# Two attention stages of a four-layer network: one order of work inside each is replaced by another

## The edit

Both stages get a loop of their own. The projections of group i+1 are issued at the head of TensorE's step i, before the values of group i, and the scores of group i+1 behind those values. `values` and the first attention's outputs get two buffers each. Queries and keys are laid out as two sequences on the two halves of the partitions (128 x 256) in place of 64 x 512, and the scores of a sequence read only its 64 partitions, without the zeros below them. In the first attention the query and key projections use banks 3 and 4, which the turned probabilities also use, and ScalarE does both exps of group i+1 before it copies the turned outputs of group i-1. The extra 33rd group of front and projections is gone in both.

```diff
+class EarlyProjections(Projections):
+
+    def __init__(self, K, jobs, banks):
+        super().__init__(K, jobs)
+        self.banks = banks
+
+    def close(self):
+        for c in (self.ready, *self.by.values()):
+            c.close(GROUPS)
+
+    def tensor(self, pe, i, free=None):
+        for j, (who, mm, _) in enumerate(self.jobs):
+            pe.wait_ge(self.by[who].sem, self.by[who].after(i - 1, self.idx[j]) if i else 0)
+            if free is not None:
+                free(pe, i, j)
+            self.K.settle(pe)
+            mm(pe, self.K.bank[self.banks[j]], i).then_inc(self.ready.sem, 1)
+
...
+def halves_product(pe, b, w, x):
+
+    for s in range(2):
+        ins = pe.matmul(b[C * s:C * s + C, 0:SEQ], w, x[0:C, s * SEQ:(s + 1) * SEQ], start=True, stop=True)
+    return ins
+
+def early_tail_stage(K, load, front, make):
+
+    nc = K.nc
+    with ExitStack() as ctx:
+        units, proj, tail, osb, scores = make(ctx)
+        ys = (tail.y, ctx.enter_context(nc.sbuf_tensor("out_other", [P, GT, C], F32)))
+        block = ctx.enter_context(nc.Block())
+        tail.stage()
+
+        @block.tensor
+        def _(pe):
+            def free(pe, n, j):
+                if j < 2:
+                    pe.wait_ge(units.tr.sem, units.tr.after(n - 1, 0))
+                else:
+                    pe.wait_ge(tail.mvd.sem, tail.mvd.after(n - 2, 0))
+
+            def late(i):
+                proj.moved(pe, min(i + 2, GROUPS - 1), 2)
+                pe.wait_ge(tail.mvd.sem, tail.mvd.after(i, 0))
+                tail.osb = osb[i % 2]
+                tail.tensor(pe, i)
+            pe.wait_ge(K.loaded[load], 16)
+            front.open_pe(pe)
+            units.open_pe(pe)
+            front.transpose(pe, 0, 7)
+            pe.wait_ge(front.xt_r.sem, front.xt_r.after(0, 1))
+            proj.tensor(pe, 0)
+            front.transpose(pe, 1, 7)
+            proj.wait_moved(pe, 0)
+            scores(pe, 0)
+            for i in range(GROUPS):
+                if i + 1 < GROUPS:
+                    pe.wait_ge(front.xt_r.sem, front.xt_r.after(i + 1, 1))
+                    proj.tensor(pe, i + 1, free if i else None)
+                for t in range(2):
+                    if i + 1 < GROUPS:
+                        proj.moved(pe, i + 1, t)
+                    units.pe_turn(pe, i, i, t)
+                if i + 2 < GROUPS:
+                    front.transpose(pe, i + 2, 7)
+                for t in range(2):
+                    units.pe_values(pe, i, i, t)
+                if i + 1 < GROUPS:
+                    proj.wait_moved(pe, i + 1)
+                    scores(pe, i + 1)
+                if i:
+                    late(i - 1)
+            late(GROUPS - 1)
+
+        @block.vector
+        def _(v):
+            v.wait_ge(K.loaded[load], 16)
+            units.open_vec(v)
+            tail.open_vec(v)
+            front.statistics(v, 0)
+            front.normalise(v, 0)
+            proj.move(v, "vec", 0)
+            front.statistics(v, 1)
+            front.normalise(v, 1)
+            steps = [[0] for _ in range(GROUPS)]
+
+            def maxima(n):
+                for s in range(2):
+                    units.vec_max(v, n, n, s, link(v, units.vec, n, steps[n], K))
+            def finish(i):
+                tail.y = ys[i % 2]
+                tail.vector(v, i)
+            maxima(0)
+            front.statistics(v, 2)
+            front.normalise(v, 2)
+            for i in range(GROUPS):
+                if i + 1 < GROUPS:
+                    proj.move(v, "vec", i + 1)
+                for t in range(2):
+                    units.vec_norm(v, i, i, t, link(v, units.vec, i, steps[i], K))
+                if i + 1 < GROUPS:
+                    maxima(i + 1)
+                if i + 3 < GROUPS:
+                    front.statistics(v, i + 3)
+                if i:
+                    finish(i - 1)
+                if i + 3 < GROUPS:
+                    front.normalise(v, i + 3)
+            finish(GROUPS - 1)
+
+        @block.scalar
+        def _(a):
+            def rows_in(n):
+                if n:
+                    a.wait_ge(proj.ready.sem, proj.ready.after(n - 1, len(proj.jobs)))
+                front.move(a, n, 7)
+            a.wait_ge(K.loaded[load], 16)
+            units.open_act(a)
+            rows_in(0)
+            proj.move(a, "act", 0)
+            rows_in(1)
+            for s in range(2):
+                units.act_exp(a, 0, 0, s)
+            for i in range(GROUPS):
+                if i + 1 < GROUPS:
+                    proj.move(a, "act", i + 1)
+                for t in range(2):
+                    units.act_move(a, i, i, t)
+                if i + 2 < GROUPS:
+                    rows_in(i + 2)
+                if False and i:
+                    tail.scalar(a, i - 1)
+                if i + 1 < GROUPS:
+                    for s in range(2):
+                        units.act_exp(a, i + 1, i + 1, s)
+                if not False and i:
+                    tail.scalar(a, i - 1)
+            tail.scalar(a, GROUPS - 1)
+
...
+def early_stage(K, load, front, make):
+
+    nc = K.nc
+    with ExitStack() as ctx:
+        units, proj = make(ctx)
+        block = ctx.enter_context(nc.Block())
+
+        @block.tensor
+        def _(pe):
+            pe.wait_ge(K.loaded[load], 16)
+            front.open_pe(pe)
+            units.open_pe(pe)
+            front.transpose(pe, 0, 7)
+            pe.wait_ge(front.xt_r.sem, front.xt_r.after(0, 1))
+            proj.tensor(pe, 0)
+            front.transpose(pe, 1, 7)
+            proj.wait_moved(pe, 0)
+            units.pe_scores(pe)
+            for i in range(GROUPS):
+                if i + 1 < GROUPS:
+                    pe.wait_ge(front.xt_r.sem, front.xt_r.after(i + 1, 1))
+                    proj.tensor(pe, i + 1)
+                if i + 2 < GROUPS:
+                    front.transpose(pe, i + 2, 7)
+                units.pe_values(pe, i)
+                if i + 1 < GROUPS:
+                    proj.wait_moved(pe, i + 1)
+                    units.pe_scores(pe)
+
+        @block.vector
+        def _(v):
+            v.wait_ge(K.loaded[load], 16)
+            units.open_vec(v)
+            front.statistics(v, 0)
+            front.normalise(v, 0)
+            proj.move(v, "vec", 0)
+            front.statistics(v, 1)
+            front.normalise(v, 1)
+            steps = [[0] for _ in range(GROUPS)]
+            units.vec_max(v, 0, link(v, units.vec, 0, steps[0], K))
+            front.statistics(v, 2)
+            for i in range(GROUPS):
+                if i + 1 < GROUPS:
+                    proj.move(v, "vec", i + 1)
+                if i + 2 < GROUPS:
+                    front.normalise(v, i + 2)
+                proj.wait_moved(v, i)
+                units.vec_sums(v, i, link(v, units.vec, i, steps[i], K))
+                if i + 3 < GROUPS:
+                    front.statistics(v, i + 3)
+                if i + 1 < GROUPS:
+                    units.vec_max(v, i + 1, link(v, units.vec, i + 1, steps[i + 1], K))
+                units.vec_add(v, i)
+
+        @block.scalar
+        def _(a):
+            def rows_in(n):
+                if n:
+                    a.wait_ge(proj.ready.sem, proj.ready.after(n - 1, len(proj.jobs)))
+                front.move(a, n, 7)
+            a.wait_ge(K.loaded[load], 16)
+            units.open_act(a)
+            rows_in(0)
+            proj.move(a, "act", 0)
+            rows_in(1)
+            units.act_exp(a, 0)
+            for i in range(GROUPS):
+                if i + 1 < GROUPS:
+                    proj.move(a, "act", i + 1)
+                if i + 2 < GROUPS:
+                    rows_in(i + 2)
+                if i + 1 < GROUPS:
+                    units.act_exp(a, i + 1)
+
...
@@ -1643,37 +1898,44 @@
     front = Front(K, "lnln", (1e-5, 1e-5), scale=K.W("a0_lnw")[:, 0:1], bias=K.W("a0_lnw")[:, 1:2])
 
     def make(ctx):
-        qT = ctx.enter_context(nc.sbuf_tensor("a0_qT", [P, NTOK], F32))
-        kT = ctx.enter_context(nc.sbuf_tensor("a0_kT", [P, NTOK], F32))
-        vt = values(ctx, nc, 1, C)
-        osb = ctx.enter_context(nc.sbuf_tensor("a0_o_sb", [P, GT, C], F32))
+        qT = ctx.enter_context(nc.sbuf_tensor("a0_qT", [P, SEQ], F32))
+        kT = ctx.enter_context(nc.sbuf_tensor("a0_kT", [P, SEQ], F32))
+        vt = [values(ctx, nc, 1, C) for _ in range(2)]
+        osb = [ctx.enter_context(nc.sbuf_tensor(f"a0_o_sb{n}", [P, GT, C], F32)) for n in range(2)]
         post = (1e-5, K.W("a0_g2"), K.W("a0_b2"), ctx.enter_context(nc.sbuf_tensor("a0_bn", [P, GT, 6], F32)),
                 ctx.enter_context(nc.sbuf_tensor("a0_mv", [P, GT, 2], F32)),
-                ctx.enter_context(nc.sbuf_tensor("a0_rstd", [P, GT], F32))[:, :], 
+                ctx.enter_context(nc.sbuf_tensor("a0_rstd", [P, GT], F32))[:, :],
                 ctx.enter_context(nc.sbuf_tensor("a0_work", [P, GT], F32))[:, :])
```

(158 more changed lines are left out.)

## The program it belongs to

```python
# first attention (h comes in normalised once already)
h = _layernorm(x, ln1_g, ln1_b)
qkv = h @ qkv_w + qkv_b
q, k, v = jnp.split(qkv, 3, axis=-1)
attn = jnp.einsum('bnc,bmc->bnm', q, k) + rel_bias
attn = jax.nn.softmax(attn, axis=-1) * scale
out = jnp.einsum('bnm,bmc->bnc', attn, v)
out = out @ proj_w + proj_b
out = _layernorm(out, ln2_g, ln2_b)
# last attention
s = (jnp.einsum('bnd,bmd->bnm', q, k) - (1.0 - mask) * 10000000000.0) * scale
s = jax.nn.softmax(s, axis=1)          # over the queries, not the keys
return jnp.einsum('bnm,bmd->bnd', s, v)
```

## The kernel as it stood

| | |
|---|---|
| median of three launches | 8866.99 us |
| the profiled execution, its own time | 8869.37 us |
| its span | 8867.5 us |
| TensorE matmuls busy | 7555.6 us (85%) |
| VectorE busy | 5637.7 us (64%) |
| ScalarE busy | 4245.7 us (48%) |
| GpSimd busy | 2646.1 us (30%) |
| first attention, about | 259 to 910 us of the span |
| last attention, about | 7490 to 7990 us of the span |

### Profiler output for the unedited kernel

One profiled execution on the slowest core, in us unless ns is written; L12 is line 12 of the kernel. 1 busy time (PEld: TensorE's weight loads), 2 busy tenths in 40 slices (PEclk: granted clock), 3 DMA queues, 4 the chain that ended last, 5 costly groups with the idle time before them and its releaser, 6 DMA issues. The chain is left out here.

```text
span 8867.5 us, 159289 instructions
## 1 busy us (share of the span) xinstructions
PE 7555.6 (85%) x55632; PEld 5366.9 (61%) x55632; DVE 5637.7 (64%) x15123; ACT 4245.7 (48%) x11820; POOL 2646.1 (30%) x3117
## 2 busy tenths in 40 slices
PE   1777899999999999999855999967778888769998
PEld 0455677767776666666533666644445555447776
DVE  1556677756665677777665666677767776554554
ACT  0222344456665777777611888834433333223443
POOL 5111455533443000000043555434432222002222
PEclk9766999999999999999955999978889999779999
DMA  1000000000000000000000000000000000000000
GB/s 29 1 1 1 1 1 1 1 1 2 2 2 13 2 2 2 2 2 2 1 0 1 2 2 2 2 1 1 1 1 1 1 1 1 1 1 1 1 1 20
DMA packets 22974, 23.54 MB, mean 3 GB/s; under 512 B 20784, under 2 KB 20912, under 8 KB 21808
## 3 DMA queue, kind: packets, MB, share of 16 engines
q1 hardware_dynamic: 18096, 13.09, 0.5%
q0 software_dynamic: 4096, 0.27, 0.1%
HBM read 9.16 MB, written 4.19 MB: 2 GB/s over the span
## 5 line engine op out<-in xcount | busy, mean ns | idle before, releaser
L1357 DVE TENSOR_REDUCE negmax<-bank 128x2 f32<-128x512 f32 (+4 forms) x2176 | 1145.9, 573 | 593.7 <-PE bank L1331 562.2
L1416 POOL TENSOR_TENSOR probs<-probs,rden 128x512 f32<-128x512 f32 (+2 forms) x1408 | 1047.2, 770 | 1391.9 <-DVE rden L1366 1091.5
L2546 PEld LDWEIGHTS bank<-weights,f_hidden 128*128 128x128 f32 x10240 | 1236.0, 192 | 296.8 <-issue 291.1
L2546 PE MATMUL bank<-weights,f_hidden 128*128 128x64 f32 x10240 | 1309.1, 275 | 0.0
L2604 ACT ACTIVATE f_hidden<-bank,weights 128x512 f32<-128x512 f32 x1032 | 653.2, 684 | 970.0 <-PE bank L2522 970.0
L1387 ACT ACTIVATE probs<-bank,negmax 128x128 f32<-128x128 f32 (+1 forms) x2560 | 1050.7, 436 | 120.9 <-DVE negmax L1357 115.6
L2522 PE MATMUL bank<-f_xT,weights 64*128 64x512 f32 x3624 | 994.6, 641 | 99.5 <-DVE f_hidden L2774 51.9
L1340 PE MATMUL bank<-weights,probs 128*128 128x128 f32 x6912 | 999.8, 277 | 18.9 <-POOL probs L1416 14.7
L1340 PEld LDWEIGHTS bank<-weights,probs 128*128 128x128 f32 x6912 | 779.5, 142 | 316.9 <-issue 234.6
L1404 ACT ACTIVATE probsT<-bank 128x512 f32<-128x512 f32 (+2 forms) x960 | 543.2, 566 | 842.8 <-PE bank L1340 840.4
L2644 POOL TENSOR_TENSOR f_sum<-f_sum,f_weighted 128x512 f32<-128x512 f32 x416 | 526.6, 1266 | 1222.4 <-DVE f_weighted L2765 1217.6
(11 more groups left out here) (335 smaller groups left out, 12783.2 us busy)
## 6 DMA issues: line engine op xcount, KB each, us to landing
out<-h SPq DMA_DIRECT2D x8, 512.0 KB, 6.7
turn_rows<-in_turns,ids POOLq DMA_INDIRECT x128, 2.3
weights<-in_image SPq DMA_DIRECT2D x1, 1296.0 KB, 8.3
weights<-in_image SPq DMA_DIRECT2D x1, 1284.5 KB, 14.6
weights<-in_image SPq DMA_DIRECT2D x1, 1240.0 KB, 9.0
masks_in<-in_masks SPq DMA_DIRECT2D x1, 960.0 KB, 4.8
weights<-in_image SPq DMA_DIRECT2D x1, 933.0 KB, 11.0
weights<-in_image SPq DMA_DIRECT2D x1, 714.5 KB, 6.3
```

The costliest lines, as they stand in the source:

```text
L1357: ins = v.tensor_reduce(self.nm[:, t % 4, k, r:r + n], b[:, c:c + n * w].rearrange("p (a b) -> p a b", a=n), AX.X, ALU.max, negate=True)
L1416: ins = p.tensor_tensor(x, x, self.rd[:, s, k, r:r + n].rearrange("p (a b) -> p a b", b=1).to_broadcast([P, n, w]), ALU.mult)
L2546: ins = pe.matmul(bank[:, at:at + C], hT[:, c % R, j * P:(j + 1) * P], self.w2[:, w * C:(w + 1) * C], start=(opens and j == 0 and e == 0) ...
```

## Measured

New time over old: 0.9968, so close to no change.

The changed kernel takes 8838.07 us (median of 10 launches, 8835.44 to 8844.63), the kernel before 8867.19 us beside it (10 launches, 8860.5 to 8873.2): ratio 0.9968, 95% interval 0.9958 to 0.9978. That is 29 us faster.

What follows compares the result with a forecast made beforehand. The prediction took a serial loop through TensorE, VectorE and ScalarE, with no engine full, to bound both stages, VectorE setting the first attention's; 8867 - 115 (last attention) + 64 (first) = about 8815 us, range 8745 to 8885.

Steps and rivals of the forecast that it cites:

- The last attention becomes 115 us shorter, 12 us a group: Last attention: the next group's projections and the exps fill TensorE's 4.05 us wait; 15.6 us a group becomes 12, saving 115 us.
- The serial loop of about 12 us: Last attention: scores, maxima 3, add, key copy and normalise 2, first sum 1.2, values 3.7, scores 2 us; 11 to 13.
- the sum that the prediction had in it: Last attention: the first sum, 1.2 us, counted between normalisation and values in the loop left after the change.
- If TensorE stays at half clock there, a group takes 13.6 us: Last attention, the other side: TensorE stays at half clock, 13.6 us a group, saving only 64 us.
- its 3.7 us for the values: Last attention: time of the values in the loop left after the change, 3.7 us a group.
- its 2 us for the scores: Last attention: time of the scores in the loop left after the change, 2 us a group.
- this unfavourable case: Both stages: last attention saves only 64 us, first loses 3.4 us a group (+109 us): 8912 us; chance of slower 0.16.
- key copy, turn, values and scores come to stand behind VectorE's normalisation: First attention: key copy follows the norms, then turns, values, scores; key copy to first biased scores about 7.5 us, was 3.3.
- The output product's wait of 1.77 us stays: First attention: the 1.77 us wait for the output product remains, because its copy now queues behind the exps.
- 2 us a group, +64 us: First attention: each group gets about 2 us longer, adding 64 us to the kernel.
- the 1 us to be given back: First attention: narrower copies and a shorter second wait give 1 us a group back.
- +4.2, -1.2 and -1.0: First attention, us a group: longer key copy to biased scores, norms now inside it, narrower copies and shorter second wait.

## Afterwards

### Why the prediction held, and which term was mis-sized

The kernel became 29 us faster because two large effects of opposite sign nearly cancel. The new last attention saves 120.3 us: with it alone the kernel took 8743.4 us beside 8863.75. The new first attention costs 94.6 us of that: with both it takes 8838.1 us. Both effects come from the new order of steps. Below, a ring is the loop of steps in which each waits for the one before it, from a step of one group to the same step of the next.

- *The last attention becomes 115 us shorter, 12 us a group.* Right: 11.7 us a group, for 15.4 (15.6 in the prediction, which divided the stage's 500 us by 32). The cause, the early issue, is right too: the new order with the old layout of queries and keys saves 142 us, the new layout with the old order 1.4 us, within its uncertainty. The serial loop of about 12 us that the prediction added up is there: 4.9 us of VectorE from the first masked scores to the normalised rows, then TensorE's row turn of 1.0, values of 3.6 and scores of 2.1 us. The row turn takes the place of the sum that the prediction had in it.
- *If TensorE stays at half clock there, a group takes 13.6 us.* It did stay there (granted clock 0.50), and a group took 11.7 us. That the forecast held at that clock is in part luck: its 3.7 us for the values was already a duration at half clock (3.68 us after), but its 2 us for the scores was one at full clock. They still came out at 2.1 us on the ring, at half clock, since VectorE starts 2.11 us after they begin; with the old layout it would have been no longer, as VectorE then starts on the first sequence after 2.06 us. The prediction gives no terms for its 13.6 us, so which of them was too large stays open. The loss that this unfavourable case had for the first attention, 3.4 us a group, nearly came true (3.2); its sum of 8912 us failed on the price of half clock.
- The matmuls on the two halves of the partitions do overlap in TensorE: the scores' eight instructions took 2.08 us at half clock, the full-height ones 3.73. The Trainium skill's page "TensorE: Matmul & The Clock Gate", section "Why this matters for your kernels", says that small-K matmuls in distinct row groups run concurrently; the trace agrees, 2.08 us.
- *In the first attention, key copy, turn, values and scores come to stand behind VectorE's normalisation.* Right, and shown: with the key copy moved ahead of the normalisation and the row turn behind the values, the kernel took 8737.9 us, 100 us less. With the old layout in the new order it took 8842.6 us, so the layout isn't the cause.
- *The output product's wait of 1.77 us stays, since its copy queues behind the exps.* Right, and somewhat more: 2.3 us on the mean of 29 groups, for 1.8 before. With the copy ahead of the exps the kernel took 8771.6 us, 66.5 us less.
- *That makes 2 us a group, +64 us.* This term was mis-sized: it measured 3.2 us a group, 23.5 for 20.3, and 94.6 us. The part that failed is above all the 1 us to be given back by narrower copies and a shorter wait for the second sequence's scores. Compare two groups whose scores ran at half clock. Before, 3.25 us from key copy to biased scores, 5.93 to the output product, 10.05 to the norms and 1.2 of norms make 20.4 us. After, 7.85, 5.86 and 10.07 make 23.8, with the norms inside the 7.85. The differences are +4.60, -0.07, +0.02 and -1.20: +3.35 us. The prediction had +4.2, -1.2 and -1.0. The narrower key copy (0.48 for 0.73 us) is already inside the 7.85, and the 0.29 us that the second wait gave back went into the longer wait for the product (2.09 for 1.77). In a group whose scores ran at full clock the loss was 1.6 us (22.0 us a group), but after its first 100 us the stage was granted only about 0.55.
- *Sum 8815 us, range 8745 to 8885.* Measured 8838, inside; the forecast gain of 52 us came out as 29: the first attention cost 31 us more than forecast (95 for 64), the last gave 5 us more (120 for 115).

The order, not the amount of work, decides in both stages: the new last attention has one serial hole filled, the new first one has a serial piece added behind the engine that sets the loop.

### What to carry to other kernels

Before issuing the next group's work early, write the ring of waits for one group (the loop of steps in which each waits for the one before), with each engine's list in its new order. Work that is early on one engine is late if a copy it needs (here the key copy, by way of a shared bank) stands at the end of another engine's list: moving that copy forward, and the row turn back, took 100 us off. Judge order and layout in separate runs: in the last attention the order without the layout was worth 142 us, both together 120 us. And price TensorE's work at the clock that the new mix of matmuls is granted, not at the old one.

### What the runs showed of the hardware

- Two 64-row matmuls on the two halves of the partitions, or two 64-column ones to the two halves of the output, overlap: eight instructions of 256 columns took 2.08 us (scores) and 1.97 us (products) at half clock, and the scores 1.13 us at full clock.
- The granted clock went down with them. In the last attention it was 0.81 with the new order and full-height matmuls, TensorE busy 296 of 350 us, and 0.50 with the half-height ones, TensorE busy 323 of 363 us, a larger share of the time; with the old order 0.72 (busy 351 of 500 us) and 0.54 (338 of 500). With it goes what the overlap saves: in the old order the layout changed the kernel by 1.4 us, and on top of the new order it cost 22 us. One group each shows what is slower at the lower clock, the row turn (1.03 for 0.60 us) and the values (3.68 for 2.63 to 3.01), while the scores give nothing back: VectorE starts on them after 2.11 us in the new layout and after 2.06 in the old, both at half clock. The Trainium skill's page "TensorE: Matmul & The Clock Gate", section "Why this matters for your kernels", advises distinct row groups for small-K matmuls; the trace agrees on the overlap, and here the kernel time did not fall with it. Which property of the new matmuls lowers the clock (height, width, or their pairs) wasn't separated and stays open.
- Granted clocks of 0.58 and 0.55 in the first attention went with 23.5 and 20.2 us a group: the same instructions in another order took 100 us less at no higher clock. And at 0.65, with the old layout in the new order, the kernel took 8842.6 us, within 5 us of the time at 0.58.
